# Second stage of a one-core kernel: z made in halves, VectorE takes more of the counts at the ends, two output buffers in the last batch

**Trace summary.** The page is one execution under the profiler, slowest core; times in us unless marked ns, Lnnn a source line. Parts: engine busy times, 40 slices in busy tenths (PEclk is TensorE's granted clock), DMA queues, the critical chain, the costliest instruction groups (busy, mean ns, idle before and its releaser), DMA issues.

```text
span 3285.6 us, 38515 instructions
## 1 busy us (share of the span) xinstructions
PE 2416.6 (74%) x12378; PEld 1999.7 (61%) x12378; DVE 2309.6 (70%) x4028; ACT 1791.0 (55%) x3425; POOL 851.5 (26%) x2430
## 2 busy tenths in 40 slices
PE   3244454632555579999999996489999469999998
PEld 2133343421443567788887875378778358888887
DVE  7878989898499766777776766567777745445443
ACT  3659889899199415555555552156666234333332
POOL 1025545456035212223232220123223210000000
PEclk7677686866765699999999995589999779999999
DMA  4000000000025115444444420132222054223232
GB/s 180 16 1 0 0 0 1 0 0 1 15 107 198 61 51 151 121 141 121 141 124 135 128 91 9 46 77 59 58 53 64 17 192 156 91 98 117 94 109 67
DMA packets 93988, 253.82 MB, mean 77 GB/s; under 512 B 17692, under 2 KB 18972, under 8 KB 86628
## 3 DMA queue, kind: packets, MB, share of 16 engines
q1 hardware_dynamic: 91236, 243.00, 23.8%
q0 software_dynamic: 2560, 8.42, 0.7%
HBM read 162.20 MB, written 22.05 MB: 56 GB/s over the span
## 4 chain that ended last, share of the span: by engine, by line
PE 56%; DVE 26%; ACT 9%; issue 3%; POOL 3%; DMA 2%; SPq 1%; POOLq 0%; DVEq 0%; ACTq 0%; PEldq 0%
PE ps L92 14%; PE ps L94 13%; PE ps L93 13%; ACT b_junk L805 5%; DVE b_junk L1291 5%; DVE c_junks L1450 4%; PE ps L2223 3%; PE ps L2062 3%; PE ps L2041 2%; PE ps L2365 2%; DVE g_pT_lo L1779 1%; PE ps L2213 1%; PE ps L2214 1%; DVE ln_stats L1131 1%; DVE b_top L1277 1%
## 5 line engine op out<-in xcount | busy, mean ns | idle before, releaser
L805 ACT ACTIVATE b_junk<-b_z,b_tk 128x2048 int8<-128x2048 f32 x260 | 516.7, 1995 | 28.7 <-POOLq L565 25.2
L1291 DVE TENSOR_SCALAR_CACHE_REDUCE b_junk<-b_z,b_tk 128x2048 int8<-128x2048 f32 x156 | 360.4, 2342 | 42.4 <-POOL b_tk L581 41.9
L630 POOL TENSOR_SCALAR e_p<-e_p,e_st 128x512 f32<-128x512 f32 x256 | 172.9, 697 | 555.9 <-DVE e_st L1579 555.9
L949 ACT ACTIVATE e_p<-ps,e_st 128x512 f32<-128x512 f32 x256 | 173.9, 686 | 144.5 <-DVE e_st L1568 144.4
L2062 PE MATMUL ps<-b_tout,xT_hi 128*128 128x512 f32 x256 | 128.1, 500 | 139.3 <-DVE xT_lo L1307 139.3
L664 POOL TENSOR_SCALAR g_p<-g_p,g_st 128x128 f32<-128x128 f32 (+3 forms) x256 | 131.6, 534 | 312.2 <-DVE g_st L1760 312.2
L1574 DVE TENSOR_TENSOR e_pT_lo<-ps,e_pT_hi 128x512 fp32r<-128x512 f32 x256 | 173.9, 680 | 46.9 <-ACT e_pT_hi L955 43.0
L579 POOL TENSOR_SCALAR b_tk<-b_tk 128x1 f32<-128x1 f32 x364 | 121.3, 333 | 221.4 <-ACT b_junk L805 178.4
L1098 ACT ACTIVATE h_sg<-ps 128x512 f32<-128x512 f32 (+1 forms) x80 | 44.3, 553 | 242.0 <-PE ps L94 241.9
L1049 ACT ACTIVATE g_p<-ps,g_st 128x128 f32<-128x128 f32 (+3 forms) x256 | 131.6, 526 | 80.7 <-DVE g_st L1755 80.7
L1871 DVE TENSOR_TENSOR h_h<-ps,h_sg 128x512 f32<-128x512 f32 (+1 forms) x80 | 50.9, 636 | 171.7 <-ACT h_sg L1098 171.5
(11 more groups left out here) (463 smaller groups left out, 8262.9 us busy)
## 6 DMA issues: line engine op xcount, KB each, us to landing
h_w<-in_l_blob SPq DMA_DIRECT2D x80, 512.0 KB, 3.7
e_g<-e_g_kept SPq DMA_DIRECT2D x32, 1024.0 KB, 6.1
e_qkw<-e_qkw_kept SPq DMA_DIRECT2D x32, 640.0 KB, 4.3
h_w<-in_l_blob SPq DMA_DIRECT2D x80, 256.0 KB
e_xs<-e_q_hi SPq DMA_DIRECT2D x128, 128.0 KB, 2.3
w_blob<-in_l_heads SPq DMA_DIRECT2D x8, 1728.0 KB, 9.7
e_g_kept<-w_g SPq DMA_DIRECT2D x8, 1024.0 KB, 6.1
e_xs<-e_k_hi SPq DMA_DIRECT2D x64, 128.0 KB, 2.3
```

What stands on the lines that cost most here:

```text
L630: pool.tensor_scalar(p, p, e_st[:, h % 2, 8 + t:9 + t], 1.0, ALU.mult, ALU.mult).then_inc(sem("e_scaled"), 1)
L805: act.activation(b_junk[:, g, :], b_z[:, i % 2, g, :], ACT.Sign, bias=cand[:, g:g + 1], scale=-1.0 if g == 1 else 1.0, accum_out=cnt[:, g: ...
L949: act.activation(e_p[:, h % 2, t, :], ps[:, (h * TB + t) % 3, :], ACT.Exp, bias=e_st[:, h % 2, t:t + 1], accum_out=e_st[:, h % 2, 4 + t:5 ...
L1291: dve.tensor_scalar(b_junk[:, g, :], b_z[:, i % 2, g, :], cand[:, g:g + 1], 0.0, ALU.is_ge, ALU.add, accum_out=cnt[:, g:g + 1])\
```

**Starting point.**

| what | value |
|---|---|
| median of 3 runs | 3283.62 us (3281.08 to 3283.78) |
| the profiled execution's own time | 3287.32 us |
| its span, first to last instruction | 3285.6 us |
| mean granted TensorE clock | 0.852 of full |
| PE, DVE, ACT, POOL busy, share of the span | 74%, 70%, 55%, 26% |
| searches of batches 0, 1, 2, 3 (from the span's start) | 203.3 to 341.8, to 508.5, to 675.7, to 824.0 us |
| end part | 824.2 to 895.1 us |

**Computes.**

```python
z = x_flat @ ternary_quant(W_syn).T + b_syn          # 2048 rows, 2048 columns
topv, _ = jax.lax.top_k(z, 204)
thresh = topv[:, -1:]
hidden = jnp.where(z >= thresh, jax.nn.relu(z), 0.0)
out = hidden @ ternary_quant(W_out).T + b_out        # 2048 rows, 512 columns
return layernorm(x + out, gamma, beta)
# in the chain: x = x + tanh(g_ffn[0]) * this, of layernorm(x)
```

**Modification.** It does five things, all in the second stage.

1. **z in halves.** `b_z_tensor` and `b_z_vector` take a list of quarters. Batch 0's z is made as before, but that of the following batches is made two quarters at a time: PE does the first half in period `B_LOW[t]` and the second in the next, DVE takes each one period later.
2. **Other periods.** `B_XN` goes from (2, 4, 7, 8) to (2, 4, 6, 8), `B_LOW` from (4, 6, 8, 9) to (3, 5, 7, 9), `B_TOP` from (7, 10, 11, 11) to (10, 11, 12, 12). PE's turning of x moves from the period of `B_LOW` to that of `B_XN`, one period ahead of ACT's copy of it.
3. **PE's order.** "Out" now comes first in a period, and the "hidden" of the next period follows it at once, ahead of turning x and of z.
4. **Counts.** In periods 1, 3, 5 and 12 of batch 0 and in periods 0, 9, 10, 11 and 12 of batch 3, DVE counts tile 1 in the odd round too, instead of ACT.
5. **The end part.** `b_y` alternates between two buffers, ACT's `b_rest_scalar` waits for the tail of two tiles before, and stands after the second quarter. DVE's sum of the tile before stands after the second quarter and the next mask after the third.

```diff
-B_XN, B_LOW, B_MADE, B_Z, B_TOP = (2, 4, 7, 8), (4, 6, 8, 9), (4, 7, 8, 9), (6, 8, 9, 10), (7, 10, 11, 11)
+B_XN, B_LOW, B_TOP = (2, 4, 6, 8), (3, 5, 7, 9), (10, 11, 12, 12)
+B_EVEN = {0: (1, 3, 5, 12), B - 1: (0, 9, 10, 11, 12)}
+def b_shared(i, r):
+    return r % 2 and r // 2 not in B_EVEN.get(i, ())
...
+        def b_y(n):
+            return xn[:, 0 if n >= TILES - TB and n % 2 else 2, :]
...
 (ACT)
-                        act.wait_ge(sem("b_tail"), n)
+                        act.wait_ge(sem("b_tail"), n - (n > TILES - TB))
...
-                        b_count_scalar(i, 2 * p + 1, 1)
+                        if b_shared(i, 2 * p + 1):
+                            b_count_scalar(i, 2 * p + 1, 1)
                 for j in range(TB):
                     for q in range(4):
                         b_hidden_scalar(B - 1, j, q)
-                    b_rest_scalar(B - 1, j)
+                        if q == 1:
+                            b_rest_scalar(B - 1, j)
...
 (DVE)
                         b_count_vector(i, 2 * p + 1, 0)
+                        if not b_shared(i, 2 * p + 1):
+                            b_count_vector(i, 2 * p + 1, 1)
...
                             for t in range(TB):
-                                if p == B_Z[t]:
-                                    b_z_vector(i + 1, t)
+                                for v in range(2):
+                                    if p == B_LOW[t] + 1 + v:
+                                        b_z_vector(i + 1, t, range(2 * v, 2 * v + 2))
...
                     for q in range(4):
                         b_hidden_vector(B - 1, j, q)
-                    if j + 1 < TB:
-                        b_mask_vector(B - 1, j + 1)
+                        if q == 1 and j:
+                            b_sum_vector(B - 1, j - 1)
+                        if q == 2 and j + 1 < TB:
+                            b_mask_vector(B - 1, j + 1)
                     if j:
-                        b_sum_vector(B - 1, j - 1)
                         b_tail_vector(B - 1, j - 1)
...
 (PE)
                 for i in range(B):
+                    if i:
+                        for q in range(2):
+                            b_hidden_tensor(i - 1, 0, q)
                     for p in range(ROUNDS // 2):
                         if i and p < 2 * TB:
                             for q in range(2):
-                                b_hidden_tensor(i - 1, p // 2, p % 2 * 2 + q)
+                                b_out_tensor(i - 1, p // 2, p % 2 * 2 + q)
+                        if i and p + 1 < 2 * TB:
+                            for q in range(2):
+                                b_hidden_tensor(i - 1, (p + 1) // 2, (p + 1) % 2 * 2 + q)
                         if i + 1 < B:
                             for t in range(TB):
-                                if p == B_LOW[t]:
+                                if p == B_XN[t]:
                                     b_turn_tensor(i + 1, t)
-                        if i and p < 2 * TB:
-                            for q in range(2):
-                                b_out_tensor(i - 1, p // 2, p % 2 * 2 + q)
-                        if i + 1 < B:
-                            for t in range(TB):
-                                if p == B_MADE[t]:
-                                    b_z_tensor(i + 1, t)
+                                for v in range(2):
+                                    if p == B_LOW[t] + v:
+                                        b_z_tensor(i + 1, t, range(2 * v, 2 * v + 2))
```

More of the change, by code:

```diff
@@ L235, in program @@
         b_raw = [w[:, :] for w in (b_raw_syn, b_raw_out)]
[L236 removed]
+        b_out = xn[:, 3, :]
+        def b_y(n):
+            return xn[:, 0 if n >= TILES - TB and n % 2 else 2, :]
         m = mem("C")
@@ L574, in b_round_pool @@
                         pool.wait_ge(sem(f"search_cnt{g}"), ROUNDS * i + r + 1)
-                        if g == 1 and r % 2:
+                        if g == 1 and b_shared(i, r):
                             k(pool.tensor_scalar(take[:, q], cnt[:, q], float(HID - 2 * SYN_K), now[:, q], ALU.is_le, ALU.mult))
@@ L798, in b_rest_scalar @@
                     if n:
-                        act.wait_ge(sem("b_tail"), n)
-                    act.activation(b_y, X[:, n, :], ACT.Identity, bias=b_ln[:, i % 3, 1, j:j + 1], scale=b_ln[:, i % 3, 0, j:j + 1])\
+                        act.wait_ge(sem("b_tail"), n - (n > TILES - TB))
+                    act.activation(b_y(n), X[:, n, :], ACT.Identity, bias=b_ln[:, i % 3, 1, j:j + 1], scale=b_ln[:, i % 3, 0, j:j + 1])\
                         .then_inc(sem("b_rest"), 1)
@@ L1267, in b_turned_vector, with b_z_vector @@
                         .then_inc(sem("ln_xT"), 1)
-                def b_z_vector(i, t):
-                    for q in range(4):
+                def b_z_vector(i, t, quarters):
+                    for q in quarters:
                         dve.wait_ge(sem("b_z_ps"), (i * TB + t) * 4 + q + 1)
@@ L1313, in b_sum_vector @@
                     dve.wait_ge(sem("b_rest"), n + 1)
-                    dve.scalar_tensor_tensor(b_y, ps[:, b_bank(n), :], b_st[:, 3:4], b_y, ALU.mult, ALU.add).then_inc(sem("b_y_used"), 1)
+                    dve.scalar_tensor_tensor(b_y(n), ps[:, b_bank(n), :], b_st[:, 3:4], b_y(n), ALU.mult, ALU.add).then_inc(sem("b_y_used"), 1)
                     dve.wait_ge(sem("b_y_used"), n + 1)
-                    k(dve.tensor_tensor(b_y, b_y, b_out, ALU.add))
-                    k(dve.bn_stats(b_st[:, 9:15], b_y))
+                    k(dve.tensor_tensor(b_y(n), b_y(n), b_out, ALU.add))
+                    k(dve.bn_stats(b_st[:, 9:15], b_y(n)))
                     k(dve.bn_aggr(b_st[:, 4:6], b_st[:, 9:15]))
@@ L1322, in b_tail_vector @@
                     n = i * TB + j
-                    k(dve.scalar_tensor_tensor(b_y, b_y, b_st[:, 4:5], b_rows[:, 0, :], ALU.subtract, ALU.mult))
+                    k(dve.scalar_tensor_tensor(b_y(n), b_y(n), b_st[:, 4:5], b_rows[:, 0, :], ALU.subtract, ALU.mult))
                     dve.wait_ge(sem("row_rstd"), TILES + n + 1)
-                    k(dve.scalar_tensor_tensor(b_y, b_y, b_st[:, 8:9], b_rows[:, 1, :], ALU.mult, ALU.add))
-                    dve.tensor_tensor(X[:, n, :], X[:, n, :], b_y, ALU.add).then_inc(sem("b_tail"), 1)
+                    k(dve.scalar_tensor_tensor(b_y(n), b_y(n), b_st[:, 8:9], b_rows[:, 1, :], ALU.mult, ALU.add))
+                    dve.tensor_tensor(X[:, n, :], X[:, n, :], b_y(n), ALU.add).then_inc(sem("b_tail"), 1)
                 b_stats_vector(0)
@@ L1336, in _ @@
                     if t:
-                        b_z_vector(0, t - 1)
+                        b_z_vector(0, t - 1, range(4))
                         b_top_vector(0, t - 1)
-                b_z_vector(0, TB - 1)
+                b_z_vector(0, TB - 1, range(4))
                 b_top_vector(0, TB - 1)
@@ L2030, in b_turn_tensor, with b_z_tensor @@
                     u.then_inc(sem("ln_xT_ps"), 1)
-                def b_z_tensor(i, t):
+                def b_z_tensor(i, t, quarters):
                     x = slice(t % 2 * P, (t % 2 + 1) * P)
                     pe.wait_ge(sem("ln_xT"), TB * xT_turn("b", i) + t + 1)
-                    for q in range(4):
+                    for q in quarters:
                         n = (i * TB + t) * 4 + q
@@ L2069, in _ @@
                         b_turn_tensor(0, t + 1)
-                    b_z_tensor(0, t)
+                    b_z_tensor(0, t, range(4))
                 for i in range(B):
+                    if i:
+                        for q in range(2):
+                            b_hidden_tensor(i - 1, 0, q)
                     for p in range(ROUNDS // 2):
```

1 line of the change is left out of this document (removed).

**Effect.** Change in run time: -1.2%.

The kernel after takes 3241.32 us (median of 4 runs, 3234.08 to 3242.91), the kernel before beside it 3282.35 (3277.53 to 3283.78). The ratio is 0.9875, with a 95% interval of 0.986 to 0.989: faster by 1.25%. The forecast was 3239, in a range of 3229 to 3254. The profiled execution of after took 3242.15 us, with a span of 3240.4.

A forecast was written before the change was run, and what follows sets the result against it. ACT bounds batches 0 and 3, DVE batches 1 and 2, and waits around a single buffer stop the end part. 6.5 + 2 x 9.3 - 0.5 + 20 = 44.6 saved gives 3239, range 3229 to 3254.

The forecast's parts named there:

- The two causes: Batch 0: ACT gives away three counts before period 12 (6.0) and loses its 1.97 wait in period 9; 6.5 saved.
- The stall of 6.4: Batches 1 and 2: DVE's idle 6.39 before a quarter not yet copied goes, as "hidden" now stands ahead of z.
- the 2.9 at the end: Batches 1 and 2: DVE's idle 2.89 at batch end gets covered by two tops, 4.4, behind its last counts.
- The two new waits of ACT: Batches 1 and 2: ACT waits for turned x behind the z half, 3.7 in period 5 and 2.8 in period 7.
- DVE's waits for POOL: Batches 1 and 2: DVE's short waits, 4.6 in eight, do not vanish but stay at about 4.6.
- the rival in which they cost nothing: Batches 1 and 2: ACT's new waits cost DVE nothing, 13 saved each, 3232; chance 0.13.
- The rival in which they take the whole stall's place: Batches 1 and 2: ACT's new waits replace the stall, 3 saved each, 3252; chance 0.17.
- the 8.20 of the earlier trace rows: End part: ACT's b_rest_scalar waits 8.20 before 855.61 for the single buffer, ahead of the next tile's copies.
- The rival at 1.2 GHz: PE stays at the low clock, a z half takes 7.5; 33 lost, 3316; chance 0.04.
- ACT free: Batches 1 and 2: the case that ACT's new waits cost nothing, 3232, chance 0.13; used for the range's lower end.
- batch 3's 4: Batch 3: bound of 4 saved if period 0's shift is absorbed and DVE finds no wait.
- the signs of being wrong: PE's clock under 0.7 or DVE waiting over 3 us in batches 1 and 2, or an end-part tile over 11.

The follow-up runs named there:

- Turning first: Kernel after, but PE turns the next tile's x ahead of the half of z in the same period; 3231.87 us, ratio 0.9841.
- the later rounds: Rounds in which the kernel after was run again unchanged, beside three other kernels; 3237.03 us, ratio 0.9866 to the kernel before.

**Why the prediction was right.**

**Batch 0, 6.5 forecast, 6.07 measured.** The two causes were there as named: the moved counts alone gave 4.01, the rest came with the later tops and the earlier turning (2.85 alone; these two were not taken apart). DVE is no longer idle for long: its waits in batch 0 fell from 22.5 to 8.5.

**Batches 1 and 2, 9.3 each, measured 9.5 and 10.1.** The steps held one by one. The stall of 6.4 went and the 2.9 at the end was covered by the two tops. The two new waits of ACT came at 3.51 and 3.15, forecast 3.7 and 2.8. DVE's waits for POOL stayed, 3.8 against the 4.6 forecast, and this is the 0.8 by which batch 2 gained more. "Turning first" showed what these waits cost: 3.5 to 3.7 in each batch. So the rival in which they cost nothing (13 saved) is the kernel that doesn't have them: there 13.2 and 13.6 were saved. The rival in which they take the whole stall's place (3 saved) is out.

**Batch 3, 0.5 lost, measured 0.09 lost.** ACT's copy of period 1 waits 5.50, forecast some 5. The extra count of period 0 costs 2.1 to 2.5 at a like clock, where the step had 2.27 for its shift; the four late counts gained 1.7 (146.88 against 148.59, both at a clock of 0.64). At 42 to 44 long steps the batch of after lost 0.4 to 0.8, as forecast; that it reads 0.09 is in part the luck of the clock. The counts from period 10 on stand back to back.

**End part, 20 saved, measured 20.1: the number was right, its reading was not.** The section on what bounds the kernel gave the stop to the single buffer, by the 8.20 of the earlier trace rows. The sum did not use that: it took DVE's and PE's work for each tile and assumed that nothing stops either. The runs show that the buffer alone gives 2.2 and DVE's order alone 17.7. The 8.20 was ACT waiting for a tail that DVE's program put behind mask and sum, and had it not waited, DVE would still have come to the next quarter just as late. The step that failed is the naming of the cause; a reader who had followed it would have built the second buffer and found 2 us. My expectation for that run, 8 to 12, did name DVE's block, and still gave the buffer far too much.

**The clock.** The forecast took 3.7 for a half of z. The rival at 1.2 GHz had 0.04, and it did not come: the clock of batch 2 is 0.76, and the halves of z of its first three tiles run at the upper level, with 0.23 from one matmul to the next, as z before. The first of them follows a pause of 0.79. The timeline of PE in batch 2 of after:

```profile
544.71 0.50 PE L2055 MATMUL ps<-b_tsyn,xT_hi 128*128 128x512 f32 x1 [0.79 <-DVE xT_lo L1276]
545.05 0.40 PE L2055 MATMUL ps<-b_tsyn,xT_lo 128*128 128x512 f32 x1
545.28 0.39 PE L2055 MATMUL ps<-b_tsyn,xT_hi 128*128 128x512 f32 x1
```

In batch 0, where PE was idle for 9.27 us ahead of z, its first matmuls come 0.43 apart, and later ones 0.23:

```profile
263.14 0.80 PE L2055 MATMUL ps<-b_tsyn,xT_hi 128*128 128x512 f32 x1 [9.27 <-DVE xT_lo L1276]
...
264.16 0.63 PE L2055 MATMUL ps<-b_tsyn,xT_hi 128*128 128x512 f32 x1
264.59 0.63 PE L2055 MATMUL ps<-b_tsyn,xT_lo 128*128 128x512 f32 x1
...
269.01 0.39 PE L2055 MATMUL ps<-b_tsyn,xT_lo 128*128 128x512 f32 x1
269.24 0.39 PE L2055 MATMUL ps<-b_tsyn,xT_hi 128*128 128x512 f32 x1
```

So the low level is there, but behind long idle stretches (in batch 2 too, at z of the last tile, behind 14.28), where PE has time to spare, and not between the pieces that the change cut. In batch 2 the long steps of "out" and z together fell from 65 to 42.

Three things in the prediction's reading of the clock were too broad. Not each "out" begins at 1.2 GHz: before, the ones at 552.81 and 583.83, behind pauses of 1.73 and 0.97, have 0.23 to 0.24 between their matmuls from the second on (the first of the two is below). Not all of z ran at 2.4: at 626.40, behind a pause of 2.32, seven of its steps are 0.42 to 0.43. And the rival's price of 7.5 for 16 matmuls is the upper level's doubled; at the 0.43 of the rows it would be 6.9. None of them changes the sum.

```profile
552.81 0.50 PE L2062 MATMUL ps<-b_tout,xT_hi 128*128 128x512 f32 x1 [1.73 <-DVE xT_lo L1307]
553.14 0.40 PE L2062 MATMUL ps<-b_tout,xT_lo 128*128 128x512 f32 x1
553.38 0.40 PE L2062 MATMUL ps<-b_tout,xT_hi 128*128 128x512 f32 x1
```

**The sum.** The terms give 44.6, the stage 45.7, the profiled executions 45.2. The medians differ by 41.0 (4 runs each) and by 46.3 in the later rounds. The forecast of 3239 lies between the two medians of after, 3241.32 and 3237.03. The lower end of the range was said to be ACT free and batch 3's 4, which adds up to 3227 and not 3229; nothing hangs on it. None of the signs of being wrong came: the clock of batches 1 and 2 is 0.76, DVE's longest wait in them 1.0, and the tails of the end part stand at most 9.96 apart.

**What to carry to other kernels.**

A long wait in the profile names who waits and for whom, but not what would have happened without it: before a buffer is doubled, look at where the releasing engine's next work stands in its own program, since an engine that works in order may be just as late. Here a time for the part that was worked out from the work of the busiest engine per tile held (20 forecast, 20.1 measured), where one from the waits would not have (8.20 of wait, 2.2 of time). And where an edit is worth less than what the untouched part of the program varies by, compare the rows that open and close the changed stretch, not the whole time: 7 us that the stage showed at once could not be seen in the medians. For a part of the stretch, compare at a like granted clock.
